# A mixture-of-experts loop with gate and up weights stationary instead of the tokens

**Profiler page.** How to read it: one execution, slowest core, us unless ns; L and a number is a source line. 1 busy time by engine, 2 the same in 40 slices (tenths; PEclk the granted TensorE clock), 3 DMA queues, 4 the chain that set the end, 5 groups by cost and what they waited for, 6 DMA issues and landing times.

```text
span 1032.9 us, 18723 instructions
## 1 busy us (share of the span) xinstructions
PE 932.5 (90%) x3566; PEld 570.1 (55%) x3567; DVE 552.7 (54%) x1405; ACT 276.5 (27%) x792; POOL 580.9 (56%) x548
## 2 busy tenths in 40 slices
PE   6999989989989955599999999999999999996786
PEld 1434534444444431477777777777777777774332
DVE  2773675967767475144444444444444444443697
ACT  2012313213031130233333333333333333332000
POOL 0413543874776577366666666666666666655900
PEclk9999999989998958699999999999999999999899
DMA  8822021011002005367676778767768776795998
GB/s 332 330 87 94 1 67 32 0 42 26 31 1 67 0 2 168 92 229 236 223 243 213 242 258 272 264 234 234 232 225 271 235 245 222 246 339 184 376 420 342
DMA packets 67205, 189.95 MB, mean 184 GB/s; under 512 B 19254, under 2 KB 19894, under 8 KB 67048
## 3 DMA queue, kind: packets, MB, share of 16 engines
q1 hardware_dynamic: 37080, 118.18, 31.3%
q0 software_dynamic: 30096, 71.43, 22.0%
HBM read 157.34 MB, written 51.49 MB: 202 GB/s over the span
## 4 chain that ended last, share of the span: by engine, by line
PE 69%; DVE 9%; DMA 6%; issue 4%; POOL 3%; DVEq 0%; ACT 0%; SPq 0%; ACTq 0%; POOLq 0%
PE bank L1494 26%; PE bank L1502 13%; PE bank L1489 7%; PE bank L1284 6%; PE bank L1329 5%; PE bank L1295 4%; DMA front<-h_rows,gid 3%; POOL slot_table L536 3%; PE bank L1389 2%; DMA front<-y_rows 2%; PE bank L1509 2%; PE bank L1353 1%; PE bank L1306 1%; PE bank L1554 1%; DVE seen L1067 1%
## 5 line engine op out<-in xcount | busy, mean ns | idle before, releaser
L1494 PE MATMUL bank<-wqkv,h2T 128*128 x1280 | 306.1, 382 | 0.0
L1494 PEld LDWEIGHTS bank<-wqkv,h2T 128*128 128x128 f32 x1280 | 231.6, 191 | 26.6
L588 POOL DMA_INDIRECT y_rows<-front,sid x160 | 163.9, 1024 | 145.4 <-issue 97.7
L578 POOL DMA_INDIRECT front<-h_rows,gid x165 | 169.1, 1025 | 64.0 <-issue 49.4
L1502 PE MATMUL bank<-wqkv,front 128*128 x320 | 166.3, 601 | 8.4 <-issue 6.3
L536 POOL DMA_INDIRECT slot_table<-pair,place x128 | 128.4, 1003 | 63.5 <-issue 33.8
L748 ACT ACTIVATE h2T<-bank 128x512 f32<-128x512 f32 x161 | 96.2, 597 | 202.4 <-PE bank L1489 202.4
L1185 DVE SCALAR_TENSOR_TENSOR front<-bank,wgt,front 128x128 f32<-128x128 f32 x160 | 56.2, 351 | 167.2 <-ACT front L754 167.2
L1284 PE MATMUL bank<-wqkv,front 128*128 128x512 f32 x256 | 123.4, 635 | 18.9 <-DVEq L866 13.8
L1489 PEld LDWEIGHTS bank<-const,front 128*128 128x128 f32 x644 | 80.2, 142 | 107.4 <-issue 94.6
L1193 DVE COPY front<-bank 128x512 f32<-128x512 f32 x160 | 110.7, 692 | 46.4 <-PE bank L1502 32.5
(11 more groups left out here) (230 smaller groups left out, 920.4 us busy)
## 6 DMA issues: line engine op xcount, KB each, us to landing
wqkv<-in_experts SPq DMA_DIRECT2D x64, 768.0 KB
front<-y_rows SPq DMA_DIRECT2D x20, 768.0 KB, 9.4
wqkv<-y_rows SPq DMA_DIRECT2D x12, 768.0 KB, 12.8
front<-in_w_mod SPq DMA_DIRECT2D x6, 1024.0 KB, 11.1
x<-in_x SPq DMA_DIRECT2D x4, 1024.0 KB, 11.3
h_rows<-h SPq DMA_DIRECT2D x4, 1024.0 KB, 4.5
out_dram<-x SPq DMA_DIRECT2D x16, 256.0 KB, 9.9
rows_a<-mod_rows SPq DMA_DIRECT2D x12, 256.0 KB, 3.5
```

Source lines behind the costliest of these rows:

```text
L578: pool.indirect_dma_start(out=xg[s], out_offset=None, in_=h2_rows[:, :], in_offset=bass.IndirectOffsetOnAxis(ap=gid[:, s:s + 1], axis=0), ...
L588: pool.indirect_dma_start(out=y_rows[:, :], out_offset=bass.IndirectOffsetOnAxis(ap=sid[:, s:s + 1], axis=0), in_=yb[s % YBUFS], in_offset ...
L1494: mm = pe.matmul(bank[2 + s % 2][:, 0:GU], xT[s % 4][:, k, :], wqkv[:, bass.ds(w + k * GU, GU)], start=(k == 0), stop=(k == KC - 1))
```

**Timings so far.**

| what | before |
|---|---|
| time, median of 3 runs (lowest to highest) | 1036.82 us (1031.71 to 1036.87) |
| the profiled execution, its span | 1035.51 us, 1032.9 us |
| TensorE matmul busy over the span | 932.5 us (90%) |
| ScalarE, VectorE, GpSimd busy over the span | 276.5, 552.7, 580.9 us |
| TensorE busy in 600 to 620 us, granted clock | 19.73 of 20 us, 1.00 |
| ScalarE busy in 600 to 620 us | 7.18 us |
| ScalarE a tile, mean ns: tokens out of PSUM, routing weight, indices, silu | 597, 203, 191, 277 |
| first gate/up matmuls of two rounds that follow each other | 506.04 and 531.70 us |

**Reference program.**

```python
logits = x @ gate_w.T                       # x: [2048, 512]
topv, topi = jax.lax.top_k(logits, 8)
rw = softmax(topv)
W = zeros((N, 64)).at[arange(N)[:, None], topi].set(rw)
gu = einsum('nh,eih->nei', x, gu_w)         # gu_w: [64, 256, 512]
gate, up = gu[..., :128], gu[..., 128:]
inter_w = silu(gate) * up * W[:, :, None]
out = einsum('nei,ehi->nh', inter_w, dp_w)  # dp_w: [64, 512, 128]
```

**Patch.** ScalarE copies the gate and up columns of a tile's expert (128 x 1024) from the slot into one of two fixed buffers, one tile ahead. Gate and up are computed as eight matmuls with blocks of these weights stationary and the 128 transposed tokens moving, so they come out with the inner features on the partitions, and inner goes into down as it is. The transpose of inner and its copy by VectorE are gone. The routing weight is multiplied into the result where VectorE takes it out of PSUM. TensorE waits for the copy instead of the load, and keeps the last tile's weight offset in a register from round to round.

```diff
@@ -195,7 +195,8 @@
         sid = sb("sid", [P, ROUND], I32)
         wgt = sb("wgt", [P, ROUND])
         xT = [h2T[:, i, :].rearrange("p (k t) -> p k t", k=KC) for i in range(4)]
-        act, inter, iT = ([region[5][:, (2 * j + i) * P:(2 * j + i + 1) * P] for i in range(2)] for j in range(3))
+        wst = [front[:, ROUND * XW + i * KC * GU:ROUND * XW + (i + 1) * KC * GU] for i in range(2)]
+        act, inter = ([region[5][:, (2 * j + i) * P:(2 * j + i + 1) * P] for i in range(2)] for j in range(2))
         yb = [region[4][:, i * D:(i + 1) * D] for i in range(YBUFS)]
 
         back = [(front[:, i * LATE * D:(i + 1) * LATE * D] if i < 3 else wqkv[:, (i - 3) * LATE * D:(i - 2) * LATE * D])
@@ -309,6 +310,7 @@
         s_plan = sem("s_plan")
 
         s_w = sem("s_w")
+        s_wst = sem("s_wst")
         s_xg = [sem(f"s_xg{i}") for i in range(ROUND)]
         s_gid = sem("s_gid")
         s_sid = sem("s_sid")
@@ -318,8 +320,6 @@
         s_G = sem("s_G")
         s_sl = sem("s_sl")
         s_in = sem("s_in")
-        s_I = sem("s_I")
-        s_iT = sem("s_iT")
         s_d = sem("s_d")
         s_y = sem("s_y")
         s_sc = [sem(f"s_sc{i}") for i in range(YBUFS)]
@@ -747,6 +747,14 @@
                     sc.wait_ge(s_G, t - 3)
                 sc.activation(h2T[:, s % 4, :], bank[s % 2][:, :], ACT.Copy).then_inc(s_xT, 1)
 
+            def take_weights(t, s):
+
+                e = sc.value_load(plan[0:1, 1, bass.ds(t, 1)], min_val=1, max_val=EXPERTS)
+                sc.wait_ge(s_w, e * 16)
+                if not (isinstance(t, int) and t < 2):
+                    sc.wait_ge(s_G, t - 1)
+                sc.activation(wst[s % 2], wqkv[:, bass.ds((e & (WSLOTS - 1)) * WROW, KC * GU)], ACT.Copy).then_inc(s_wst, 1)
+
             def silu(t, s):
                 sc.wait_ge(s_G, t + 1)
                 if not (isinstance(t, int) and t < 2):
@@ -757,7 +765,7 @@
 
                 col = sc.value_load(plan[0:1, 0, bass.ds(t, 1)], min_val=0, max_val=DUMMY_COL)
                 if not (isinstance(t, int) and t < ROUND):
-                    sc.wait_ge(s_in, t - ROUND + 1)
+                    sc.wait_ge(s_y, t - ROUND + 1)
                     sc.wait_ge(s_sc[s % YBUFS], 16 * (ROUND // YBUFS) * r + 16 * (s // YBUFS - 1))
                 e = ((col >> (SLOT_COLS.bit_length() - 1)) + (EXPERTS - 1)) & (EXPERTS - 1)
                 sc.activation(wgt[:, s:s + 1], xg[s][:, bass.ds(e + D, 1)], ACT.Copy).then_inc(s_wgt, 1)
@@ -766,11 +774,13 @@
             def round_act(r):
                 for s in range(ROUND):
                     take_x(r * ROUND + s + 1, s + 1)
+                    take_weights(r * ROUND + s + 1, s + 1)
                     own_pairs(r * ROUND + s, r, s)
                     silu(r * ROUND + s, s)
 
             take_x(0, 0)
             sc.wait_ge(s_plan, 2)
+            take_weights(0, 0)
             for i in range(4):
                 sc.wait_ge(s_tbl[i], 16)
             round_act(0)
@@ -1178,33 +1188,23 @@
 
             def gated(t, s):
 
-                ve.wait_ge(s_wgt, t + 1)
                 ve.wait_ge(s_sl, t + 1)
                 if not (isinstance(t, int) and t < 2):
-                    ve.wait_ge(s_I, t - 1)
-                ve.scalar_tensor_tensor(out=inter[s % 2], in0=bank[2 + s % 2][:, INNER:GU],
-                                        scalar=wgt[:, s:s + 1], in1=act[s % 2],
-                                        op0=ALU.mult, op1=ALU.mult).then_inc(s_in, 1)
+                    ve.wait_ge(s_d, t - 1)
+                ve.tensor_tensor(inter[s % 2], bank[2 + s % 2][:, P:2 * P], act[s % 2], ALU.mult).then_inc(s_in, 1)
 
             def take_y(t, r, s):
                 ve.wait_ge(s_d, t + 1)
+                ve.wait_ge(s_wgt, t + 1)
                 if not (isinstance(t, int) and t < YBUFS):
                     ve.wait_ge(s_sc[s % YBUFS], 16 * (ROUND // YBUFS) * r + 16 * (s // YBUFS))
-                ve.tensor_copy(yb[s % YBUFS], bank[4 + s % 2][:, :]).then_inc(s_y, 1)
-
-            def take_inter(t, s):
-                ve.wait_ge(s_I, t + 1)
-                if not (isinstance(t, int) and t < 2):
-                    ve.wait_ge(s_d, t - 1)
-                ve.tensor_copy(iT[s % 2], bank[6 + s % 2][:, 0:P]).then_inc(s_iT, 1)
+                ve.tensor_scalar(yb[s % YBUFS], bank[4 + s % 2][:, :], wgt[:, s:s + 1], None, ALU.mult).then_inc(s_y, 1)
 
             def round_ve(r):
                 for s in range(ROUND):
                     t = r * ROUND + s
                     if not (isinstance(t, int) and t < 2):
                         take_y(t - 2, r if s >= 2 else r - 1, (s - 2) % ROUND)
-                    if not (isinstance(t, int) and t < 1):
-                        take_inter(t - 1, (s - 1) % 2)
                     tokens(t + AHEAD, (s + AHEAD) % ROUND)
                     gated(t, s)
 
@@ -1220,7 +1220,6 @@
                 with ve.If(r < used):
                     round_ve(r)
             take_y(used * ROUND - 2, used - 1, ROUND - 2)
-            take_inter(used * ROUND - 1, ROUND - 1)
             take_y(used * ROUND - 1, used - 1, ROUND - 1)
 
 
@@ -1489,49 +1488,43 @@
                     mm = pe.transpose(bank[s % 2][:, k * P:(k + 1) * P], xg[s][:, k * P:(k + 1) * P], ident)
                 mm.then_inc(s_T, 1)
 
-            def gate_up(t, s, w):
-                for k in range(KC):
-                    mm = pe.matmul(bank[2 + s % 2][:, 0:GU], xT[s % 4][:, k, :], wqkv[:, bass.ds(w + k * GU, GU)],
-                                   start=(k == 0), stop=(k == KC - 1))
+            def gate_up(t, s):
+                for j in range(2):
+                    for k in range(KC):
+                        mm = pe.matmul(bank[2 + s % 2][:, j * P:(j + 1) * P], wst[s % 2][:, k * GU + j * INNER:k * GU + (j + 1) * INNER],
+                                       xT[s % 4][:, k, :], start=(k == 0), stop=(k == KC - 1))
                 mm.then_inc(s_G, 1)
 
             def down(t, s, w):
-                pe.wait_ge(s_iT, t + 1)
+                pe.wait_ge(s_in, t + 1)
                 if not (isinstance(t, int) and t < 2):
                     pe.wait_ge(s_y, t - 1)
-                pe.matmul(bank[4 + s % 2][:, :], iT[s % 2], wqkv[:, bass.ds(w + KC * GU, D)],
+                pe.matmul(bank[4 + s % 2][:, :], inter[s % 2], wqkv[:, bass.ds(w + KC * GU, D)],
                           start=True, stop=True).then_inc(s_d, 1)
 
-            def turn_inter(t, s):
-                pe.wait_ge(s_in, t + 1)
-                if not (isinstance(t, int) and t < 2):
-                    pe.wait_ge(s_iT, t - 1)
-                pe.transpose(bank[6 + s % 2][:, 0:P], inter[s % 2], ident).then_inc(s_I, 1)
-
-            def expert_of(t):
+            kept = pe.alloc_register("pe_last_at")
+
+            def weights_at(t):
 
                 e = pe.value_load(plan[0:1, 1, bass.ds(t, 1)], min_val=1, max_val=EXPERTS)
-                return (e & (WSLOTS - 1)) * WROW, e * 16
+                return (e & (WSLOTS - 1)) * WROW
 
             def round_pe(r):
 
                 again = not isinstance(r, int)
-                w, loaded = {}, {}
-                w[0], loaded[0] = expert_of(r * ROUND)
+                w = {}
+                if again:
+                    w[-1] = pe.snap(kept, min_val=0, max_val=(WSLOTS - 1) * WROW)
                 for s in range(ROUND):
                     t = r * ROUND + s
                     turn(t + 1, r + (s + 1) // ROUND, (s + 1) % ROUND)
-                    pe.wait_ge(s_w, loaded[s])
+                    pe.wait_ge(s_wst, t + 1)
                     pe.wait_ge(s_xT, t + 1)
-                    if again or t >= 1:
-                        turn_inter(t - 1, (s - 1) % 2)
-                    gate_up(t, s, w[s])
-                    if again and s == 0:
-                        w[-1] = expert_of(t - 1)[0]
-                    if s + 1 < ROUND:
-                        w[s + 1], loaded[s + 1] = expert_of(t + 1)
+                    gate_up(t, s)
+                    w[s] = weights_at(t)
                     if again or t >= 1:
                         down(t - 1, (s - 1) % 2, w[s - 1])
+                pe.reg_mov(kept, w[ROUND - 1])
 
             pe.wait_ge(s_plan, 2)
             pe.wait_ge(s_shx, TILES)
@@ -1542,8 +1535,7 @@
                 with pe.If(r < used):
                     round_pe(r)
             end = used * ROUND
-            turn_inter(end - 1, 1)
-            down(end - 1, 1, expert_of(end - 1)[0])
+            down(end - 1, 1, pe.snap(kept, min_val=0, max_val=(WSLOTS - 1) * WROW))
 
             for g in range(TILES):
                 if g >= BACK:
```

**Outcome.** The kernel now needs 1.4% less time.

| what | before | after |
|---|---|---|
| time, median (lowest to highest) of 10 runs | 1035.73 us (1031.71 to 1038.88) | 1019.99 us (1016.86 to 1024.34) |
| span of the profiled execution | 1032.9 us | 1019.2 us |
| starts of the first and the last gate/up record | 426.1 and 945.6 us | 427.9 and 932.2 us |
| ScalarE busy over the span | 276.5 us | 423.8 us |
| VectorE busy over the span | 552.7 us | 507.5 us |

The ratio is 0.9856 with a 95% interval of 0.9834 to 0.9877: 1.4% less time, a small change that is clear of the noise. The forecast was 1026 us, 1011 to 1049. From its first to its last gate and up the expert loop went from 519.5 to 504.3 us, which is nearly all of the 15.7 us by which the median fell.

A forecast was written before the change was run, and what follows sets the result against it. The prediction took TensorE to bound the expert loop, with ScalarE level: about 3.07 us a tile and 25.1 us a round against 25.66, over 20 rounds 11 us less, giving 1026 us, range 1011 to 1049.

The forecast's parts named there:

- TensorE bounds the loop: Expert loop: TensorE sets the pace with no gaps, 3.13 us a tile before and 3.01 to 3.11 us after.
- ScalarE stays just beside it: Expert loop: ScalarE, one tile ahead, needs about 3.1 us a tile, level with TensorE; only its throughput counts.
- 0.40 us for each of two register loads: ScalarE's tile: two terms of 0.40 us in its sum of about 3.1 us, for register loads.
- The 0.35 us of idle time seen before the change: ScalarE ahead of the routing weight: idle time read as about the cost of a register load ahead of the copy.
- the three short instructions: ScalarE's tile: routing weight, indices and silu, entered as 0.30, 0.10 and 0.25 us in its 3.1 us sum.
- The rival outcome: ScalarE's register loads and waits do not overlap copies: 3.3 us a tile, 26.6 a round, about 1056 us; slower 0.28.
- Sixteen short matmul records with a weight load each: TensorE's gate and up: sixteen 128-column records at 0.107 to 0.114 us make 1.72 to 1.82 us, weight loads just hidden.
- 0.2 to 0.3 us a round back for dropped register loads: TensorE where a round of eight tiles begins: a round costs 25.66 us, not 25.06; dropped loads return 0.2 to 0.3.
- eight tiles of 3.07 us: Expert loop: the forecast's pace after the change, about 3.07 us for each tile of a round.
- 25.1: Expert loop: forecast time in us of a round after the change, against 25.66, over 20 rounds 11 us less.

**Why the prediction was right, and which terms were mis-sized.**

The main cause of the 1.4% is TensorE's own queue, which set the pace before and after. Rounds of eight tiles went from 25.66 to 24.70 us. Of these 0.96 us, 0.4 came from the tiles and 0.6 from the round's head, the extra time in which TensorE stood idle or slow around the first down of a round; waits for gathered tokens took part of it back.

1. *TensorE bounds the loop, and ScalarE stays just beside it.* The first half was right: adding a second 1.06 us copy to ScalarE in every tile lengthened the loop by only 30 us over 159 tiles (504.3 to 534.4, in one run), 0.19 us a tile. The second half was mis-sized. The forecast gave ScalarE 3.1 us a tile, with 0.40 us for each of two register loads. In the changed kernel it takes about 2.6 us and then waits 0.51 us a tile for TensorE's transposes (500 to 900 us). Of the two loads, the one ahead of the routing weight costs nothing: the routing weight starts as the copy ends (704.68 us, copy from 703.64 for 1.06 us), so this load runs while ScalarE copies. The one ahead of the weight copy is still seen: ScalarE stands idle there for 0.52 us a tile, 0.46 where the profile names no transfer that it waits for. The 0.35 us of idle time seen before the change was thus not a cost that adds at each load. The Trainium skill, page "Perfetto Trace Analysis", section "Sequencer Loop", says that a sequencer pushes engine instructions into a queue and carries out control instructions itself; the trace agrees, with the 0.00 us between copy and routing weight. The rest of the excess is the three short instructions (routing weight, indices, silu), put at 0.65 us together and measured at 0.46. The rival outcome, 3.3 us on ScalarE and 1056 us, did not come: 2.6 us are 0.5 us below TensorE's pace.

2. *Sixteen short matmul records with a weight load each take 1.72 to 1.82 us instead of 1.73.* Right: 1.79 us, 0.112 us a record. The transposes and the 65-column matmuls of the profile before gave that price. The change takes 0.11 us of transpose out and puts 0.06 us back, so a tile goes from 3.133 to 3.083 us: 159 x 0.05 = 8 us.

3. *0.2 to 0.3 us a round back for dropped register loads.* The right place, less than half the size: 0.60 us in most rounds, 19 times, 11 us or more, the larger half of the gain. Keeping the last tile's offset in a register, alone on the kernel before, made a round 25.46 us instead of 25.66 (1030.99 us, a ratio of 0.9966 to the kernel before timed beside it); the rest of the change without it made one of 24.91 instead of 24.70 (1024.00 us, 0.9910). So this register load costs 0.2 us a round either way. Moving the load ahead of the round's first gate and up behind the last gate and up as well (1029.47 us, 0.9933) gave back another 0.10 us a round in the median, 0.25 in the shortest round, 25.21 us. In the program TensorE needs this value to address the weights; in the changed kernel it reads those of gate and up at a fixed place, and no load stands ahead of a round's first gate and up. So 0.3 of the 0.6 us are shown to be register loads, 0.45 at best. The rest went with the change too, but no run isolates it, and its cause stays open.

4. *The step that was missing: faster tiles meet the gathers.* The forecast kept all other waits as they were. Transposes waited 18.1 us for gathered tokens in 500 to 900 us of the changed kernel, 4.1 us before. Gathering six tiles ahead instead of five shortened the loop of the kernel before by 4.7 us (519.5 to 514.8; ratio 0.9969) and that of the changed kernel by 10.4 (504.3 to 493.9; ratio to before 0.9760). 5.7 us of the gain were lost there, by single profiled executions; the ratios give 3 and 10 us. With gathers six ahead on both sides, the change is worth 0.9760 / 0.9969 = 0.979.

The sum: with gathers six ahead on both sides the loop falls by 20.9 us (514.8 to 493.9). 8 us of that are tiles, and 13 us are the 19 heads, which in that run of the kernel before cost 0.68 us on average (0.59 to 0.93). With gathers five ahead the 5.7 us come off, which leaves the 15.2 us by which the loop fell.

The forecast's own terms, eight tiles of 3.07 us and a head of 0.60 less 0.2 to 0.3, make about 24.9 us a round. Its sum went on with 25.1, 0.56 off 25.66, 11 us in all and 1026 us where 1019.99 were measured. The path and the price of the short records were right. That the size came out as near as it did is partly luck: the head was taken some 8 us too small, and the loss of 5.7 us to the gathers, which was left out, made up for most of that.

**What to carry to other kernels.**

Look at the seams of an unrolled loop as well as at its steady tile: 0.6 us at a round's head, once in eight tiles and half or more of it register loads, was worth more here than the 0.05 us that each tile gained. An idle gap ahead of an instruction on an engine with slack doesn't price the register load in it: behind a long instruction the load may run in its shadow, behind a wait it shows again. When the limiting engine gets faster, ask again whether transfers issued a fixed number of tiles ahead still land in time.

**What the runs showed of the hardware that was not expected.**

- Float32 matmul records of 128 columns with a weight load each came every 0.112 us (sixteen in 1.79 us), and 256-column records every 0.216 us (eight in 1.73 us), with the granted clock at 1.00: the same work in records of half the columns took 3.5% longer. The Trainium skill, page "TensorE: Matmul & The Clock Gate", section "Back-to-back issue gap", says that the spacing is set by both the weight load and the matmul; the trace agrees in kind: matmuls of only 65 columns, each with a 128-column weight load, came no faster than every 0.114 us (22 of the router in the kernel before, 299.8 to 302.2 us).
- A 1024-column copy in ScalarE takes 1.06 us; a second one right behind it adds 0.96 us (start to start). The register load behind such a copy did not show (0.01 us idle a tile), the one ahead of it did (0.46 us idle in tiles where nothing else is named).
- A register load in TensorE's queue that the next matmul's address depends on cost 0.20 us at a round's head for the one ahead of down, and 0.10 us in the median (0.25 at best) for the one ahead of gate and up, while the load behind every gate and up showed no cost in the steady tiles.
